# Self attention of a decoder: the loads of later stages held back, the folds, scores and queries reordered, the second attends in one piece, the projection transposed

**Profile.** One profiled execution on the slowest core, in us unless ns is written; L12 is line 12 of the kernel. 1 busy time (PEld: TensorE's weight loads), 2 busy tenths in 40 slices (PEclk: granted clock), 3 DMA queues, 4 the chain that ended last, 5 costly groups with the idle time before them and its releaser, 6 DMA issues. The chain is left out here.

```text
span 314.9 us, 5376 instructions; the slowest of 8 cores (300.8 to 314.9 us)
## 1 busy us (share of the span) xinstructions
PE 262.5 (83%) x2072; PEld 206.7 (66%) x2072; DVE 193.7 (62%) x494; ACT 122.5 (39%) x266; POOL 52.7 (17%) x54
## 2 busy tenths in 40 slices
PE   6988586899995589986999992987999939999981
PEld 6987476769885357875888892545777723468640
DVE  3696034197198679434665555398597652796495
ACT  2585134330502297544323230697544421224210
POOL 1065000000006525230000000202543100042000
PEclk9989787556997599996999999688888866888886
DMA  6989983000000000000000000000000000000000
GB/s 142 293 238 307 272 250 119 4 0 2 2 0 1 0 2 0 0 2 0 2 0 0 3 0 1 0 0 2 1 0 1 2 0 0 0 2 0 1 18 18
DMA packets 8684, 13.27 MB, mean 42 GB/s; under 512 B 3529, under 2 KB 5970, under 8 KB 8274
## 3 DMA queue, kind: packets, MB, share of 16 engines
q1 hardware_dynamic: 8658, 12.93, 14.0%
HBM read 12.66 MB, written 0.26 MB: 41 GB/s over the span
## 5 line engine op out<-in xcount | busy, mean ns | idle before, releaser
L1159 ACT ACTIVATE ge_silu_g<-ge_ps_g 128x512 f32<-128x512 f32 x18 | 10.8, 598 | 26.0 <-PE ge_ps_g L52 26.0
L495 PE MATMUL sa_ps_o<-sa_m_heads,sa_queries 128*128 128x128 f32 x128 | 18.2, 310 | 0.0
L495 PEld LDWEIGHTS sa_ps_o<-sa_m_heads,sa_queries 128*128 128x128 f32 x128 | 17.4, 222 | 0.6 <-issue 0.2
L1131 PEld LDWEIGHTS ge_ps_y<-g_w_ge_wd,ge_hT 128*128 128x128 f32 x144 | 17.3, 192 | 0.6
L1236 DVE TENSOR_TENSOR ge_hT<-ge_silu_g,ge_ps_u 128x512 f32<-128x512 f32 x18 | 12.4, 688 | 8.7 <-PE ge_ps_u L52 5.4
L52 PE MATMUL ge_ps_g<-ge_xT_halves,ge_wg_halves 128*128 128x512 f32 x54 | 17.4, 433 | 0.0
L1131 PE MATMUL ge_ps_y<-g_w_ge_wd,ge_hT 128*128 128x128 f32 x144 | 17.4, 275 | 0.0
L52 PE MATMUL sa_ps_o<-sa_xnT,sa_a_halves 128*128 128x256 f32 x72 | 14.1, 343 | 2.9 <-ACT sa_queries L531 2.9
L52 PE MATMUL ge_ps_u<-ge_xT_halves,ge_wu_halves 128*128 128x512 f32 x54 | 16.0, 406 | 0.0
L531 ACT ACTIVATE sa_queries<-sa_ps_o,sa_q_bias 128x256 f32<-128x256 f32 x24 | 10.9, 484 | 9.7 <-PE sa_ps_o L52 9.0
L52 PEld LDWEIGHTS sa_ps_o<-sa_xnT,sa_a_halves 128*128 128x128 f32 x72 | 11.9, 237 | 3.8 <-issue 3.5
(11 more groups left out here) (362 smaller groups left out, 662.8 us busy)
## 6 DMA issues: line engine op xcount, KB each, us to landing
sa_x_all<-in_x_all SPq DMA_DIRECT2D x4, 512.0 KB, 10.3
g_w_ge_wg<-in_ge_wg SPq DMA_DIRECT2D x1, 1152.0 KB, 9.0
g_w_ge_wu<-in_ge_wu SPq DMA_DIRECT2D x1, 1152.0 KB, 11.8
g_w_ge_wd<-in_ge_wd SPq DMA_DIRECT2D x1, 1152.0 KB, 15.3
sa_wqT<-in_sa_wqT SPq DMA_DIRECT2D x2, 256.0 KB, 5.1
sa_wkT<-in_sa_wkT SPq DMA_DIRECT2D x2, 256.0 KB, 6.5
g_w_sa_wvT<-in_sa_wvT SPq DMA_DIRECT2D x1, 512.0 KB
g_w_sa_wp<-in_sa_wp SPq DMA_DIRECT2D x1, 512.0 KB
```

What stands on the lines that cost most here:

```text
L495: mm = pe.matmul(y, oT[:, b, h, P * u : P * u + P], mh[:, at_bank, at, :], start=False, stop=(n == H - 1))
L1131: mm = pe.matmul(ps_y[e % 3][:, t, :], hT[:, (C * e + c) % 6, P * t : P * t + P], wd[:, e, c, :], start=(c == 0), stop=(c == C - 1))
L1159: act.activation(sg[:, n % 2, :], ps_u[n % 2][0][:, :], ACT.Silu).then_inc(silu_ready, 1)
```

**Timings so far.**

| what | value |
|---|---|
| time, median of 3 runs (lowest to highest) | 315.06 us (312.18 to 322.63) |
| the profiled execution's own time | 316.71 us |
| its span on the slowest core (core 3); span of all cores | 314.9 us; 300.8 to 314.9 us |
| TensorE, VectorE, ScalarE, GpSimd busy | 83%, 62%, 39%, 17% of the span |
| first attend of half 0 starts | 56.74 us |
| second addition to x (the end of self attention) starts | 95.07 us |
| first matmul of the next stage starts | 96.88 us |
| GpSimd's first use of the experts' weights | 104.89 us |

**Task.**

```python
x = x + attn(layernorm(x))          # self attention, the part that changes
x = x + gathered_attention(...)     # then gated experts, a state space layer,
...                                 # a cross attention and dense experts

def attn(inputs, Wkv, bkv, Wq, bq, Wp, bp):      # H, HD = 16, 64; D = 128
    s, b, _ = inputs.shape                       # 16, 256: the scores run over the 16 sequences
    k, v = split(inputs @ Wkv + bkv, 2, axis=-1) # each to (s, b, H, HD)
    q = inputs @ Wq + bq
    attn = softmax(einsum('sbhd,tbhd->bhst', q, k) / HD**0.5, axis=-1)
    o = einsum('bhst,tbhd->sbhd', attn, v).reshape(s, b, H * HD)
    return o @ Wp + bp
```

**Patch.** Loads: SyncE starts the weights of cross attention (`xa`, 2.2 MB) and of the gated experts (`ge`, 3.5 MB) only when the first attends (both pieces of half 0) are done, and those of the state space layer and the dense experts (`ss`, `te`) in the next stage's own block. Folds: the heads are taken so that neighbouring matmuls use the upper and the lower 64 rows, in two pieces with one signal each, and the folded values go to four banks instead of two. Queries of half 1 and scores of half 0 alternate, mostly two and two. All turned x and folded values are copied by ScalarE, none by VectorE. The second exponential is queued ahead of the copies of the attended rows. The attends of half 1 follow those of half 0 with no projection between them, only some filling matmuls. The projection has the folded matrix as the weights and both sequences as the moving side (256 columns), so that it comes out transposed; the constant is then a column that ScalarE adds in its copy, and TensorE transposes the result back. VectorE counts the second group of indices ahead of the first addition.

```diff
-        for name in w.groups:
-            if name not in ("own", "sa_bq"):
-                w.start(sp, name)
+        for name in ("sa_vp", "idx", "ga"):
+            w.start(sp, name)
+        sp.wait_ge(attended, 2)
+        for name in ("xa", "ge"):
+            w.start(sp, name)
...
-        def fold_queries(n):
-            for h in heads[4 * n : 4 * n + 4]:
...
-            mm.then_inc(a_mm, 1)
+        def fold_queries(half):
+            pe.wait_ge(qk_loaded[half], 32)
+            for i in range(4):
+                for n in (2 * half, 2 * half + 1):
+                    h = heads[4 * n + i]
...
+            mm.then_inc(a_mm, 2)
...
         turn(2)
         turn(3)
         queries(1, range(3))
-        fold_values(0)
-        fold_values(1)
+        fold_bias()
+        pe.wait_ge(q_ready, H)
         pe.wait_ge(xallT_ready, 4)
-        scores(0, range(4))
-        for n in range(3):
-            queries(1, [3 + n])
-            mm = scores(0, range(4 * n + 4, 4 * n + 8))
-        mm.then_inc(scored, 1)
+        queries(1, [3, 4])
+        scores(0, [0, 1, 2])
+        queries(1, [5, 6])
+        scores(0, [3, 4])
+        queries(1, [7, 8])
+        scores(0, [5, 6])
         turn(4)
         turn(5)
-        queries(1, range(6, 8))
-        fold_values(2)
-        queries(1, range(8, 10))
+        queries(1, [9, 10])
+        scores(0, [7, 8, 9])
+        queries(1, [11, 12])
+        scores(0, [10, 11])
+        queries(1, [13, 14])
+        scores(0, [12, 13])
+        queries(1, [15])
+        scores(0, [14, 15]).then_inc(scored, 1)
         turn(6)
         turn(7)
-        fold_values(3)
-        queries(1, range(10, H))
...
-        scores(1, range(HT)).then_inc(scored, 1)
+        fold_values(0)
+        pe.wait_ge(xallT_ready, NTURN)
+        scores(1, range(8))
+        fold_values(1)
+        scores(1, range(8, HT)).then_inc(scored, 1)
...
-        def project(u, b):
...
-            y = psum_bank[y_bank[u]][:, D * b : D * b + D]
-            pe.matmul(y, one[:, :], crow[:, :], start=True, stop=False)
-            for n, h in enumerate(heads):
-                at_bank, at = place(h)
-                mm = pe.matmul(y, oT[:, b, h, P * u : P * u + P], mh[:, at_bank, at, :], start=False, stop=(n == H - 1))
...
+        def project(u, some):
             pe.wait_ge(o_copied, 2 * 4 * (u + 1))
+            y = psum_bank[y_bank[u]][:, 0 : B * P]
+            for n in some:
+                at_bank, at = place(heads[n])
+                mm = pe.matmul(y, mh[:, at_bank, at, :], oT[:, :, heads[n], P * u : P * u + P], start=(n == 0), stop=(n == H - 1))
...
+        def turn_y(u):
+            pe.wait_ge(y_copied, u + 1)
+            for b in range(B):
+                mm = pe.transpose(psum_bank[turned_bank[u]][:, D * b : D * b + D], yT[:, u, b, :], ident[:, :])
+            mm.then_inc(y_turned, 1)
...
-        attend(0, 0)
-        attend(0, 1)
-        fold_bias()
-        project(0, 0)
-        attend(1, 0)
-        attend(1, 1)
-        project(0, 1)
-        project(1, 0)
-        project(1, 1)
+        attend(0, 0, range(IN))
+        keep_busy(pe, ps_x[0][:, 0:P], ident[:, :], 3)
+        attend(0, 1, range(IN))
+        pe.wait_ge(o_copied, 2)
+        keep_busy(pe, psum_bank[y_bank[0]][:, 0:P], ident[:, :], 6)
+        attend(1, 0, range(IN))
+        attend(1, 1, range(IN))
+        project(0, range(H))
+        project(1, range(4))
+        turn_y(0)
+        project(1, range(4, H))
+        turn_y(1)
...
+        soften(1)
         copy_o(0, 0)
-        soften(1)
         copy_o(0, 1)
-        act.wait_ge(crow_mm, 1)
-        act.activation(crow[:, :], psum_bank[CROW_BANK][0:1, 0:D], ACT.Copy).then_inc(crow_ready, 1)
         copy_o(1, 0)
         copy_o(1, 1)
+        act.wait_ge(ccol_ready, 1)
+        copy_y(0)
+        copy_y(1)
         take_logs(act)
...
         softmax(0)
         softmax(1)
         count_rows(dve)
+        count_rest(dve)
         add(0)
         unpack_counts(dve)
...
+    @block.sync
+    def _(sp):
+        w.start(sp, "ss")
+        w.start(sp, "te")
```

More of the change, by code:

```diff
@@ L194, in count_groups, with count_rest @@
         dve.tensor_reduce(packed[:, BATCH * n : BATCH * n + BATCH, :], hits[:, :, :, :], AX, ALU.add).then_inc(step, 1)
+    def count_rest(dve):
+        count_groups(dve, 1)
     def unpack(dve):
-        count_groups(dve, 1)
         base = 11 + 2 * (BATCH + 1)
@@ L219, in finish_bias @@
         dve.wait_ge(counted, 3)
-    return count_rows, unpack, take_logs, finish_bias
+    return count_rows, count_rest, unpack, take_logs, finish_bias
 def self_attention(nc, block, stack, x, ident, w, sems, own_norm, all_norm, next_norm, bias):
@@ L255, in self_attention @@
     idle = m.sb("idle_operand", [P, P])
-    crow = m.sb("const_row", [1, D])
+    ccol = m.sb("const_column", [D, 1])
+    yT = m.sb("yT", [D, U, B, P])
     qk = m.sb("queries", [D, S // 2, B, H, 2])
@@ L259, in self_attention @@
     oT = qk[:, :, :, :, :].rearrange("d s b h e -> d (s b h e)").rearrange("d (b h s) -> d b h s", b=B, h=H)
-    count_rows, unpack_counts, take_logs, finish_bias = row_counter(m, w, bias)
+    count_rows, count_rest, unpack_counts, take_logs, finish_bias = row_counter(m, w, bias)
     probsT = m.sb("probsT", [P, U, HT, 2 * Q])
@@ L280, in self_attention @@
     a_mm, a_high, a_low, qbias_mm, qbias_ready = (m.sem(n) for n in ("a_mm", "a_high", "a_low", "qbias_mm", "qbias_ready"))
-    crow_mm, crow_ready, q_mm, q_ready, m_mm, m_ready = (m.sem(n) for n in ("crow_mm", "crow_ready", "q_mm", "q_ready", "m_mm", "m_ready"))
+    ccol_mm, ccol_ready, q_mm, q_ready, m_mm, m_ready = (m.sem(n) for n in ("ccol_mm", "ccol_ready", "q_mm", "q_ready", "m_mm", "m_ready"))
     xn_ready, xn_pool, xn_turned, xallT_ready, zeroed = (m.sem(n) for n in ("xn_ready", "xn_pool", "xn_turned", "xallT_ready", "zeroed"))
@@ L284, in self_attention @@
     attended, o_copied, projected, x_out = (m.sem(n) for n in ("attended", "o_copied", "projected", "x_out"))
-    idle_ready, xallT_late = m.sem("idle_ready"), m.sem("xallT_late")
+    idle_ready, y_copied, y_turned = m.sem("idle_ready"), m.sem("y_copied"), m.sem("y_turned")
     qk_loaded = [m.sem(f"qk_loaded{n}") for n in range(2)]
@@ L290, in self_attention @@
     o_banks = [[(0, 1, 2, 3), (6, 7, 4, 0)], [(2, 3, 4, 5), (6, 7, 0, 2)]]
-    y_bank = [1, 3]
+    y_bank, turned_bank = [1, 3], [6, 7]
     Q_BANKS = ((4, 5, 0, 1), (0, 1, 2))
-    M_BANKS = (3, 5)
-    CROW_BANK = 3
+    M_BANKS = (3, 0, 1, 2)
+    CCOL_BANK = 3
     def q_bank(u, n):
@@ L300, in m_bank @@
     def m_bank(n):
-        return psum_bank[M_BANKS[n % 2]]
+        return psum_bank[M_BANKS[n]]
     def place(h):
@@ L360, in _, with query_bias @@
         bq = w["sa_bq"]
-        def fold_queries(n):
-            for h in heads[4 * n : 4 * n + 4]:
-                r, c = HD * (h % 2), h // 2
-                bank, at = place(h)
-                mm = pe.matmul(ps_o[:, bank, P * at : P * at + P], wqT[r : r + HD, c, :], wkT[r : r + HD, c, :], start=True, stop=True)
-            mm.then_inc(a_mm, 1)
-        pe.wait_ge(qk_loaded[0], 32)
+        def fold_queries(half):
[3 more added lines that the diff above has]
+                    h = heads[4 * n + i]
+                    r, c = HD * (h % 2), h // 2
+                    bank, at = place(h)
+                    mm = pe.matmul(ps_o[:, bank, P * at : P * at + P], wqT[r : r + HD, c, :], wkT[r : r + HD, c, :], start=True, stop=True)
+            mm.then_inc(a_mm, 2)
+        def query_bias(some):
+            for c in some:
+                mm = pe.matmul(ps_x[0][:, 2 * c : 2 * c + 2], wkT[:, c, :], bq[:, c, :], start=True, stop=True)
+            return mm
         fold_queries(0)
         fold_queries(1)
[L372 to L377, removed]
         def turn(j):
@@ L406, in _, with fold_values @@
         wvT, wp, bv, bp = w["sa_wvT"], w["sa_wp"], w["sa_bv"], w["sa_bp"]
[L408 to L418, removed]
-                at_bank, at = place(h)
-                mm = pe.matmul(m_bank(n)[:, P * at : P * at + P], wvT[r : r + HD, c, :], wp[r : r + HD, c, :], start=True, stop=True)
-            mm.then_inc(m_mm, 1)
+        def fold_values(pair):
+            if pair == 0:
+                pe.wait_ge(ccol_ready, 1)
+            pe.wait_ge(q_ready, U * H)
+            for i in range(4):
+                for n in (2 * pair, 2 * pair + 1):
+                    h = heads[4 * n + i]
+                    r, c = HD * (h % 2), h // 2
+                    at_bank, at = place(h)
+                    mm = pe.matmul(m_bank(n)[:, P * at : P * at + P], wvT[r : r + HD, c, :], wp[r : r + HD, c, :], start=True, stop=True)
+            mm.then_inc(m_mm, 2)
         def fold_bias():
+            w.wait(pe, "sa_vp")
             pe.wait_ge(zeroed, 1)
-            pe.wait_ge(o_copied, 4)
-            row = psum_bank[CROW_BANK][0:1, 0:D]
+            pe.wait_ge(a_low, 4)
+            column = psum_bank[CCOL_BANK][:, 0:1]
             for c in range(HP):
```

(110 more changed lines are left out.)

**Forecast.** TensorE was taken to set self attention's pace but be kept from its work. Terms 6.7 + 3.5 + 3 - 1.5 - 3 gave nearly 9 us, about 1 us less for small loads: forecast 306 us, range 296 to 315.

**After the run.** The kernel now needs 3.9% less time.

The changed kernel took 300.81 us (median of 4 runs, 299.82 to 301.34) against 313.62 us before; the ratio is 0.961, 95% interval 0.950 to 0.972. Side by side a second time it was 300.97 against 312.27 us, ratio 0.965 (0.958 to 0.972). The medians take in every execution; the ratios leave out those that ran slower with one die at a lower granted clock, and without the one of 322.63 us the median before is 312.2 us. So the changed kernel is faster by about 11 to 12 us.

The account below looks back on a forecast made before the run.

Parts of the forecast that it names:

- the sum of 9 us: Self attention, the first 95 us: 6.7 + 3.5 + 3 - 1.5 - 3, forecast as nearly 9 us saved.
- attends without a stop: Self attention's attends: early exponential, no projection between attends and no matmul for the constant behind them save 3 to 4 us.
- the clock: TensorE in self attention, at half clock from 56 us: a clock that recovers earlier was counted as 3 us saved.
- a copy and a transposition: Behind the last projection of self attention: extra work of the new form, counted as 1.5 us lost.
- Held loads, an earlier start of the attends: Scores: holding loads returns most of 5.7 us of issue gaps; first attends, at 56.7 us, should begin near 50.
- New order ahead of the attends: Before the attends: pairing queries with scores, and folds on both row halves, returns about 2 us of waits for copies.
- The cost of the held loads: Under attends and projections: 5.7 MB of loads, 23 us at 246 GB/s, bring back some 3 us of gaps.
- the 1 us that was counted: Next stage: small loads of later stages running under it make the gain about 1 us less.
- The form of the projection: Projection: same columns, half the weight loads; its 128 instructions cost about 16 or 28 us, clock deciding more than form.
- The strongest way to no gain: Second attends stalled by loads, half clock through the whole projection, costing it 12 us more; time ends near 316 us.

**Why the prediction was right, and what in its sum was mis-sized.**

The forecast was 306 us, faster, with a range of 296 to 315 us; measured were 300.8 and 301.0. The direction, the place (self attention) and what the held loads give came out as forecast; the sum of 9 us was 2 to 4 us short of the measured gain. The sum came this near in part by luck: behind the start of the attends its terms were wrong in both directions and cancelled. It counted 3.5 us for attends without a stop, 3 for the clock, 1.5 against it for a copy and a transposition and 3 against it for the loads, 2 us in all (ahead of it 6.7, measured 7.8 and 9.1); the stretch from the first attends to the end of self attention (called the tail here) became 1.8 us shorter in one pair of profiles and 3.6 in the other, for other reasons.

**The main cause** is two parts of about equal weight that add up. With the loads alone held back, the old kernel fell from 311.7 to 305.7 us; with the rest of the change alone, loads at the start as before, it took 305.7 us as well; both together took 301.0 us beside 312.3 for the old kernel. The held loads pay ahead of the attends: alone they let them start at 51.5 us instead of 56.2. The rest of the change pays in both places: alone it let them start at 53.8 us. Its parts (the order ahead of the attends, the folds, the copies, the constant, the projection) were not tried one by one, but for the order of the tail. Behind self attention nothing was gained: from there to the end it is 211.7 us before and 212 to 213 after, as the mean of the cores.

**Held loads, an earlier start of the attends: right.** The prediction let most of the 5.7 us of gaps in the scores go, and the first attends begin near 50 us instead of 56.7. They began at 48.4 (mean of the cores, 56.2 before). Gaps in the scores, mean of the cores: 5.9 us before, 2.5 with the loads held alone, 4.7 with the rest of the change alone, 0.7 with both. In one slice of 4 us TensorE worked 0.28 us under the loads and 3.45 us without them. The loads are therefore the cause of most of the gaps, of the first and longest above all, which fell from 3.2 to 4.1 us to 0.2 to 0.6. That TensorE waits in them for its own instructions was not tried by itself. What speaks for it is that nearly all of the gaps stand in the shortest and most numerous matmuls (scores, some 13 ns apart), that the engine shows nothing else that it waits for, and where they stand: in each kernel at the same few places of TensorE's list on the cores, 125 to 128 matmuls or a multiple of that apart, which with one weight load for each matmul is 250 to 256 instructions. The Trainium skill, Runtime: NRT & Kernel Launch, section Instruction fetch mechanics, says that an engine's sequencer fetches its instructions in blocks of 16 KiB (256 instructions) through a DMA queue of its own, and that the cost of crossing a block is mostly hidden. The trace agrees with the blocks (that spacing, and 16 packets of 0.26 MB in all in an instruction queue of the changed kernel). If the gaps are that cost, it is not hidden here: beside a DMA share of 0.95 a gap was 3.8 us, and on an idle DMA still 0.6 us in the new order and up to 2.6 us in the old.

**New order ahead of the attends: right, a little more than counted.** The prediction gave 2 us for it, as fewer waits for copies. The first attends came 2.4 us earlier by it under the early loads (56.2 to 53.8) and 3.1 us under the held ones (51.5 to 48.4). About half of that is a surprise: a gap in the scores shrinks too. In the old list one of about 2 us stands in 256 scores in a row, where the DMA is idle, and holding the loads left it there; the new list has longer folding matmuls in the middle of the row, and gaps of 0.6 to 1.0 us. The other half goes by the waits in the traces to ScalarE's list, in which an exponential no longer stands ahead of eight copies that TensorE needs (with the loads alone held TensorE waited 1.8 us for them); it was not tried by itself.

**Attends without a stop and no constant behind them, 3 to 4 us: the right size, for another reason.** The prediction took it that TensorE is held up between the attends, by the projection there and by the late exponential. In the old kernel it was not: TensorE idled 3.9 us in its whole tail, with 1.5 us of waits for copies, and the 4.9 us that VectorE waited for the exponential passed while TensorE attended and projected. The changed kernel idles 3.0 us there and fills a further 3.9 us with filling matmuls (mean of the cores). What went is the constant: folding and adding it took about 6 us of TensorE in the old tail, and folding it ahead of the attends takes 2.6 us on the core where it was read. The new order is needed by the new projection all the same: with the whole projection of the first half put between the attends, and the exponential behind the first copies, TensorE idled 7.5 us, the tail grew from 35.2 to 38.0 us and the kernel to 304.9 us, since each projection then waits 2.3 us for the copies of its own attends.

**The clock, 3 us for an earlier recovery: wrong in the place that was named.** The mean granted clock of the tail is 0.80 and 0.78 in the two profiles before, 0.79 and 0.81 in the two after. The step that failed was to expect that a TensorE that runs through gets its full clock back sooner. It was busy 8.00 of 8 us from 56 us on core 0 (2.93 us of it with filling matmuls), and the clock stayed at 1.2 GHz. The clock did give something back ahead of the attends, where the prediction had no term for it: right behind the gap in the scores, from 36 to 40 us, TensorE was granted 0.50 to 0.65 on the eight cores before, and 1.00 on all with the loads alone held. The same instructions up to the first attends then took 1.4 us less.

**The cost of the held loads, 3 us under the attends and projections: nothing that can be seen.** With the loads at the start the mean tail was 1.4 us shorter (33.8 against 35.2 us), but that is the clock: cores at the same granted clock in the attends have the same tail, 37.3 to 37.7 us at 0.57 to 0.59 and 30.1 to 30.6 us at 1.00, whether the loads run under it or not. The attends and the projections have longer matmuls than the scores, and few gaps came. In the next stage, with the small loads under it, the 1 us that was counted cannot be seen.

**The form of the projection: right that it matters little.** The whole takes 14.2 us at full clock by the rate of its last 24 instructions against 15.8 before, and the transposition back with its copy costs 1.0 us behind the last projection.

**The strongest way to no gain** was that the loads stall the second attends as they had stalled the scores, with the clock at half through the whole projection. The trace of the changed kernel shows no such gap beside the held loads, and half clock on core 0 only up to about 73 us; the projection ran from 68.7 us on, for the most part at full clock.

**What to carry to other kernels.**

Gaps with no awaited engine, in a stretch with a DMA share near 0.9 and hundreds of short matmuls, are worth an experiment that holds the loads: start what is needed late behind work with longer matmuls, where the same bytes cost nothing that could be seen here, against 4.7 us ahead of the attends. A long run of short matmuls has gaps even on an idle DMA (about 2 us in 256 scores here); longer matmuls in the middle of it may help, which was not tried by itself. In an engine's list, put what waits long (an exponential behind a softmax; ScalarE idled 4.4 us for it) behind the copies that another engine needs now, and put another half's work between a product and the copies that feed the next one.

Before counting on a wait of one engine, look whether the engine that sets the pace waits as well: VectorE's 4.9 us were hidden. And compare tails core by core at the same granted clock; a mean over cores at different clocks showed 1.4 us here that were not there.

**What was not expected of the hardware.**

The same program at the same place runs at different clocks on cores side by side. In the changed kernel self attention ended at 77.6 us on core 1 and at 87.0 on core 0, with the first attends at 47.3 and 49.3. Busy time by slice of core 1:

```profile
56.00:64.00 8.00, 7.25 (x119) 6.33 (x115) 7.90 (x15) 4.37 (x8) 0.00 (x0) 0.79 0.89 331
64.00:72.00 8.00, 8.00 (x39) 7.01 (x38) 7.38 (x17) 0.47 (x1) 0.00 (x0) 1.00 0.99 334
```

Core 0 was granted 0.50 in both slices. From 40 to 48 us both had been granted 1.00. Why one fell and the other did not stays open. It is worth more than any term of the sum: in the two profiles of the changed kernel the tail took 30.3 and 30.4 us on the cores that were at 1.00 through the attends, and 37.4 to 37.7 us on those at 0.57 to 0.59.

In one profile of the old kernel six cores, two of one die and all four of the other, were granted 0.81 for most of the time from 204 us on, and their state space stage took 4 to 5 us longer than on the other two. The Trainium skill, TensorE: Matmul & The Clock Gate, section Seeing it yourself, tells of a limiter that takes a whole die to 13/16 of the clock when three of its cores run dense matmuls. The level agrees with the trace, 0.81; that it holds for the whole die does not, since from 228 to 240 us, with TensorE busy throughout on all eight cores, two cores of the first die were at 1.00 beside two at 0.81.
